# Adjacency laid out by keys on the host, its epsilon folded into the product, expert numbers in PSUM, and VectorE adding the residual

## What was changed

The host lays out the adjacency by keys, so that a contiguous load brings the transposed tile; the transposes, their evacuation and the tile adjT go. The product becomes one operation, (adjacency + epsilon) times exponentials. The numbers 0 to 7 are copied once to a free stretch of psX and read there by the one-hot. The sum that finds row positions writes integers at once. The q and k projection and its evacuations move one step later, the output transposes and the normalisation one step earlier. The identity matmul of the residual goes; VectorE adds the projection to x1 where ScalarE copied it.

```diff
 # load (SyncE), at the head of a turn; before: after s_ap, two batches ahead
+                if has(b, 1, NB):
+                    _, q = use(i, par, 1)
+                    ge_apart(sp, s_mul, GR * b)
+                    src = adj_t[b + 1] if isinstance(b, int) else adj_t[ds(b + 1, 1)].rearrange("o p k -> (o p) k")
+                    sp.dma_start(adj_in[:, q, :], src).then_inc(s_adjin[q], DMA)
...
 # ScalarE
-                    if m == 1 and has(b, 2, NB):
+                    if m == 2 and has(b, 2, NB):
                         act.wait_ge(s_qkp, b + 3)
                         ge(act, s_parts, b + 2)
                         s.activation(qk[:, :], psQ[:, :], ACT.Copy).then_inc(s_qf, 1)
...
-                    if m == 2 and has(b, 2, NB):
+                    if m == 3 and has(b, 2, NB):
                         h, q = use(i, par, 2)
                         ge(act, s_store[q], DMA * h)
                         s.activation(part_of(q, 0), halves(psQ), ACT.Copy).then_inc(s_qk, 1)
...
-                    if m == 5 and has(b, -1, NB):
-                        ge_apart(act, s_y, b)
-                        s.activation(x1[:, tile_span((b - 1) * NC, NC)], psR[:, N:2 * N], ACT.Copy).then_inc(s_res, 1)
...
-                    if m == 6 and has(b, 1, NB):
-                        _, q = use(i, par, 1)
-                        act.wait_ge(s_ap, b + 2)
-                        ge(act, s_mul, GR * b)
-                        s.activation(adjT[:, q, :, :], psQ[:, :].rearrange("p (c k) -> p c k", c=NC),
-                                     ACT.Identity, bias=adj_eps[:, 0:1]).then_inc(s_a, 1)
...
 # VectorE
+                v.tensor_copy(psX[:, N:N + E], iota_e[:, :]).then_inc(s_wts, 1)     # once
...
-                            link.count(v.tensor_reduce(posf[:, :, :], possel[:, :, :, :], AX.X, ALU.add))
-                        v.tensor_copy(posi[:, qe, :], posf[:, :, :].rearrange("p c s -> p (c s)")).then_inc(s_pos, 1)
+                            v.tensor_reduce(posi[:, qe, :].rearrange("p (c s) -> p c s", c=NC), possel[:, :, :, :],
+                                            AX.X, ALU.add).then_inc(s_pos, 1)
...
 # reciprocal: from the end of step 2 to ahead of its product; `on`: from ahead of the product of step 3 to the end of step 2
...
                     if m == 6 and tail:
+                        ge_apart(dve, s_y, b)
+                        ge(dve, s_xb, b)
+                        mine = x1[:, tile_span((b - 1) * NC, NC)]
+                        v.tensor_tensor(mine, psR[:, N:2 * N], mine, ALU.add).then_inc(s_res, 1)
                         ge_apart(dve, s_res, b)
...
-                        v.tensor_tensor(pT[:, m % 4, :].rearrange("p (j c q) -> p j c q", j=2, c=NC),
-                                        psT[:, m % 2, :].rearrange("p (j c q) -> p j c q", j=2, c=NC),
-                                        adjT[:, par, :, qc * P:(qc + 1) * P].unsqueeze(1)
-                                        .broadcast_to([P, 2, NC, P]), ALU.mult).then_inc(s_mul, 1)
+                        v.scalar_tensor_tensor(out=pT[:, m % 4, :].rearrange("p (j k) -> p j k", j=2),
+                                               in0=adj_in[:, par, qc * N:(qc + 1) * N].unsqueeze(1)
+                                               .broadcast_to([P, 2, N]), scalar=ADJ_EPS,
+                                               in1=psT[:, m % 2, :].rearrange("p (j k) -> p j k", j=2),
+                                               op0=ALU.add, op1=ALU.mult).then_inc(s_mul, 1)
...
-                            onehot[:, :, :, :], iota_e[:, :].unsqueeze(1).unsqueeze(1).broadcast_to([P, NC, SLOTS, E]),
+                            onehot[:, :, :, :], psX[:, N:N + E].unsqueeze(1).unsqueeze(1).broadcast_to([P, NC, SLOTS, E]),
...
 # TensorE: the projection of q and k
-                    if m == 1 and has(b, 2, NB):
+                    if m == 2 and has(b, 2, NB):
                         _, q = use(i, par, 2)
                         pe.wait_ge(s_xT, b + 3)
-                        ge(pe, s_a, b + 1)
+                        ge(pe, s_qk, b + 2)
...
 # the output transposes
-                    if m == 2 and has(b, -1, NB):
+                    if m == 1 and has(b, -1, NB):
...
-                        t_.matmul(y, onT[:, c * P:(c + 1) * P], wT[:, 3, :], start=True, stop=False)
-                        ins = t_.matmul(y, ident[:, :], x1[:, tile_span((b - 1) * NC + c, 1)],
-                                        start=False, stop=True)
+                        ins = t_.matmul(y, onT[:, c * P:(c + 1) * P], wT[:, 3, :], start=True, stop=True)
...
-                    if m == 6 and has(b, 1, NB):
-                        for c in range(NC):
-                            for c0 in range(NC):
-                                ins = t_.transpose(psQ[:, c * N + c0 * P:c * N + (c0 + 1) * P],
-                                                   adj_in[:, q, c0 * N + c * P:c0 * N + (c + 1) * P], ident[:, :])
```

More of the change, by code:

```diff
@@ L110, in __call__, with adj_moe_kernel @@
         return (self.word >> (3 * (u + off + 1))) & 7
-def adj_moe_kernel(nc, x, adj, Wq, Wk, Wv, Wo, bo, Wg, bg, W1t, b1t, W2t, b2, out):
+def adj_moe_kernel(nc, x, adj_t, Wq, Wk, Wv, Wo, bo, Wg, bg, W1t, b1t, W2t, b2, out):
     NB, N, D = x.shape
@@ L139, in adj_moe_kernel @@
     x_v = x.rearrange("b (c p) d -> b p c d", p=P)
-    adj_v = adj.rearrange("b (c p) k -> b p c k", p=P)
     out_v = out[0:T].rearrange("(b c p) d -> b p c d", c=NC, p=P)
@@ L195, in adj_moe_kernel @@
         vaug = sb("vaug", [P, 2, NC, HEADS, VW])
-        adjT = sb("adjT", [P, 2, NC, N])
         nmax = sb("nmax", [P, 4, 2])
@@ L219, in adj_moe_kernel @@
         possel = sb("possel", [P, NC, SLOTS, E])
-        posf = sb("posf", [P, NC, SLOTS])
         posi = sb("posi", [P, 2, NC * SLOTS], U32)
@@ L279, in adj_moe_kernel @@
         s_v = sem("s_v")
-        s_ap = sem("s_ap")
-        s_a = sem("s_a")
         s_s = sem("s_s")
@@ L422, in body @@
                     small_weights()
+                if has(b, 1, NB):
[3 more added lines that the diff above has]
+                    sp.dma_start(adj_in[:, q, :], src).then_inc(s_adjin[q], DMA)
                 if has(b, 2, NB):
                     h, q = use(i, par, 2)
-                    ge_apart(sp, s_ap, b + 1)
-                    sp.dma_start(chunks(adj_in[:, q, :]), batch_of(adj_v, b + 2)).then_inc(s_adjin[q], DMA)
                     ge_apart(sp, s_parts, b + 3)
@@ L495, in _ @@
                                  base=0, pattern=[[-1, P]], channel_multiplier=1))
+            link.count(g.iota(iota_e[:, :], pattern=[[1, E]], base=0, channel_multiplier=0,
+                              allow_small_or_imprecise_dtypes=True))
             link.count(g.memset(neg_half[:, :], -0.5))
@@ L510, in later_constants @@
                                   base=T, channel_multiplier=1))
-                for tile, step, n in ((iota_e, 1, E), (base, CAP, E), (ebase, CAP, E), (iota_t, 1, NTILES)):
+                for tile, step, n in ((base, CAP, E), (ebase, CAP, E), (iota_t, 1, NTILES)):
                     link.count(g.iota(tile[:, :], pattern=[[step, n]], base=0, channel_multiplier=0,
@@ L633, in body @@
                         ins.then_inc(s_x2, 1)
-                    if m == 1 and has(b, 2, NB):
-                        act.wait_ge(s_qkp, b + 3)
-                        ge(act, s_parts, b + 2)
-                        s.activation(qk[:, :], psQ[:, :], ACT.Copy).then_inc(s_qf, 1)
                     if m == 2 and has(b, -2, NB):
@@ L641, in body @@
                     if m == 2 and has(b, 2, NB):
+                        act.wait_ge(s_qkp, b + 3)
+                        ge(act, s_parts, b + 2)
+                        s.activation(qk[:, :], psQ[:, :], ACT.Copy).then_inc(s_qf, 1)
+                    if m == 3 and has(b, -1, NB):
+                        act.wait_ge(s_ontp, b)
+                        s.activation(onT[:, :], psR[:, 0:N], ACT.Copy).then_inc(s_ont, 1)
+                    if m == 3 and has(b, 2, NB):
                         h, q = use(i, par, 2)
@@ L644, in body @@
                         s.activation(part_of(q, 0), halves(psQ), ACT.Copy).then_inc(s_qk, 1)
-                    if m == 3 and has(b, -1, NB):
-                        act.wait_ge(s_ontp, b)
-                        s.activation(onT[:, :], psR[:, 0:N], ACT.Copy).then_inc(s_ont, 1)
                     if m == 4 and has(b, -2, NB):
@@ L754, in body @@
                         link.after()
-                        link.count(v.tensor_reduce(posf[:, :, :], possel[:, :, :, :], AX.X, ALU.add))
                         link.count(v.tensor_tensor(rows[:, qe, :, 1, D + 1:D + 2], rows[:, qe, :, 0, D + 1:D + 2],
                                                    egap[:, :].unsqueeze(2), ALU.mult))
[L758 to L762, removed]
+                    if m == 2 and tail:
+                        dve.wait_ge(s_otp, b)
+                        link.count(v.reciprocal(rec[:, :].unsqueeze(2),
```

(46 more changed lines are left out.)

## The program it belongs to

```python
# x: 32 batches x 256 tokens x 128; 8 heads of 16; 8 experts, hidden 512, 2 per token
xl = layernorm(x); q, k, v = heads(xl @ Wq.T), heads(xl @ Wk.T), heads(xl @ Wv.T)
scores = q @ k.T / sqrt(16) + log(adj + 1e-6)
x = x + (softmax(scores) @ v) @ Wo.T + bo
xl = layernorm(x); top2 = top_k(xl @ Wg.T + bg, 2)
x = x + sum over e in top2 of prob_e * (relu(xl @ W1[e].T + b1[e]) @ W2[e].T + b2[e])
```

## Baseline

| | |
|---|---|
| Median of 3 runs | 808.41 us (807.80 to 808.79) |
| Profiled execution | 807.96 us, span 806.2 us, mean granted clock 0.971 |
| Busy in the span | PE 708.1, DVE 594.3, ACT 592.4, POOL 569.4 us |
| Busy from 50 to 450 us | PE 364.24, DVE 363.51, ACT 339.72, POOL 295.84 us of 400, clock 1.00 |
| Two successive q and k projections (L985) start at | 251.04 and 265.55 us |
| In that turn, one-hot on DVE (L820) | 259.33 us, for 0.68 us |
| In that turn, first subtraction on POOL (L563) | 258.80 us, for 1.16 us |

### Its profile

How to read it: one execution, slowest core, us unless ns; L and a number is a source line. 1 busy time by engine, 2 the same in 40 slices (tenths; PEclk the granted TensorE clock), 3 DMA queues, 4 the chain that set the end, 5 groups by cost and what they waited for, 6 DMA issues and landing times.

```text
span 806.2 us, 29397 instructions
## 1 busy us (share of the span) xinstructions
PE 708.1 (88%) x7313; PEld 619.1 (77%) x7314; DVE 594.3 (74%) x1915; ACT 592.4 (73%) x1571; POOL 569.4 (71%) x707
## 2 busy tenths in 40 slices
PE   3599989989899899898998996399999999999994
PEld 1477777777777777777777774299999999999993
DVE  1478998989989999899998995366666555565552
ACT  3468888888888888888888884277777777677762
POOL 5635777877778777777787745376878778778685
PEclk9989999999999999999999997599999999999997
DMA  2956746455464564544645551244445444444453
GB/s 69 209 146 159 207 119 161 113 141 153 117 151 123 135 159 114 144 133 122 170 102 151 162 152 41 70 58 68 66 61 70 64 64 68 63 68 65 62 69 30
DMA packets 109764, 88.68 MB, mean 110 GB/s; under 512 B 12440, under 2 KB 99104, under 8 KB 109728
## 3 DMA queue, kind: packets, MB, share of 16 engines
q1 hardware_dynamic: 85056, 68.95, 33.0%
q0 software_dynamic: 24096, 19.03, 17.0%
q10 hardware_dynamic: 576, 0.27, 0.1%
HBM read 51.87 MB, written 36.32 MB: 109 GB/s over the span
## 4 chain that ended last, share of the span: by engine, by line
PE 57%; DVE 13%; issue 12%; DMA 6%; ACT 5%; POOL 3%; DVEq 2%; POOLq 1%; SPq 1%; ACTq 0%
PE psO L954 8%; PE psS L1086 7%; PE psT L1086 6%; PE psR L1098 6%; PE psQ L1098 6%; PE psT L939 5%; DVE pT L785 5%; PE psQ L985 4%; PE psS L930 4%; DMA out<-yw,xr 4%; ACT ex L611 3%; PE psR L992 2%; DVE onehot L820 2%; PE psR L1021 2%; PE psR L1012 2%
## 5 line engine op out<-in xcount | busy, mean ns | idle before, releaser
L591 POOL DMA_INDIRECT out<-yw,xr x136 | 211.7, 1557 | 76.7 <-DVE yw L904 39.6
L611 ACT ACTIVATE ex<-psS,nmax 128x256 f32<-128x256 f32 x512 | 214.5, 471 | 63.2 <-DVE nmax L750 52.7
L750 DVE TENSOR_REDUCE nmax<-psS 128x2 f32<-128x512 f32 x256 | 174.8, 683 | 53.3 <-PE psS L930 53.0
L542 POOL DMA_INDIRECT routed_rows<-rows,posi x128 | 127.1, 993 | 74.7 <-DVE posi L793 42.8
L785 DVE TENSOR_TENSOR pT<-psT,adjT 128x512 f32<-128x512 f32 x256 | 173.3, 677 | 0.6 <-PE psT L939 0.6
L939 PE MATMUL psT<-ident,ex 128*128 128x128 f32 x1024 | 155.8, 274 | 0.0
L892 DVE TENSOR_SCALAR hT<-psT,b1T 128x128 f32<-128x128 f32 x272 | 82.9, 346 | 97.0 <-PE psT L1086 96.2
L939 PEld LDWEIGHTS psT<-ident,ex 128*128 128x128 f32 x1024 | 121.4, 142 | 3.7
L930 PE MATMUL psS<-kp,qp 96*128 96x256 bf16 x512 | 99.7, 276 | 13.1 <-DMA kp<-qk_parts 11.7
L702 ACT ACTIVATE hT<-psS,b1T 128x128 f32<-128x128 f32 x272 | 83.7, 358 | 14.6 <-issue 12.2
L954 PE MATMUL psO<-pT,vaug 128*32 128x128 f32 x2048 | 82.9, 280 | 11.5 <-DVE pT L785 11.5
(11 more groups left out here) (139 smaller groups left out, 1209.3 us busy)
## 6 DMA issues: line engine op xcount, KB each, us to landing
qk_parts<-parts SPq DMA_DIRECT2D x32, 384.0 KB, 2.7
xr<-routed_rows SPq DMA_DIRECT2D x136, 65.0 KB, 1.9
adj_in<-in_adj SPq DMA_DIRECT2D x32, 256.0 KB, 3.4
qp<-qk_parts SPq DMA_DIRECT2D x32, 192.0 KB
kp<-qk_parts SPq DMA_DIRECT2D x32, 192.0 KB
xin<-in_x SPq DMA_DIRECT2D x32, 128.0 KB, 3.2
qp<-qk_parts SPq DMA_DIRECT2D x32, 128.0 KB
kp<-qk_parts SPq DMA_DIRECT2D x32, 128.0 KB
```

The lines of the kernel that those rows point to most:

```text
L542: g.indirect_dma_start(xs, bass.IndirectOffsetOnAxis(ap=posi[:, q, k:k + 1], axis=0), rows[:, q, c, s, :], None).then_inc(s_sc[q], DMA)
L591: g.indirect_dma_start(out, bass.IndirectOffsetOnAxis(ap=xr[:, v, D:D + 1].bitcast(U32), axis=0), yw[:, v, :], None, compute_op=ALU.add).t ...
L611: ins = s.activation(ex[:, m % 2, j * N:(j + 1) * N], psS[:, m % 2, j * N:(j + 1) * N], ACT.Exp, bias=nmax[:, m % 4, j:j + 1])
L750: v.tensor_reduce(nmax[:, (m + 2) % 4, :], psS[:, m % 2, :].rearrange("p (j k) -> p j k", j=2), AX.X, ALU.max, negate=True).then_inc(s_max, 1)
```

## Forecast, written ahead of the run

The prediction took no engine as full: a chain of waits alternating between TensorE and VectorE bounds each 14.5 us batch. VectorE's terms about cancel; 0.7 us from TensorE's half times 32 batches, 22 us, gives 786 us, range 773 to 802 us.

## On the chip

Faster: a run takes 3.3% less time than it did.

The changed kernel took 781.89 us (779.8 to 782.11, 4 runs), the kernel before 808.6 us in the same session: a ratio of 0.9666, 95% interval 0.9652 to 0.968. That is 26.7 us, or 0.83 us for each of the 32 batches. The profiled execution has a span of 780.2 us at the same mean granted clock as before, 0.971. The last batch's addition of 1 (to the exponential of the gap between the two gate values) starts at 506.4 us before and at 479.4 us after, so the difference arises in the first stage.

What follows compares the result with a forecast made beforehand.

Steps and rivals of the forecast that it cites:

- the part of each of 32 batches in which TensorE sets the pace: First half of an attention batch, where the chain of waits runs through TensorE; claimed to shorten by say 0.7 us.
- 0.6 to 1.0 us: Range claimed for what remains to be gained per batch in the TensorE half; 0.7 us was taken.
- the other parts, which were to cancel on VectorE: On VectorE, 0.49 us saved on the one-hot and 0.41 us added by the residual were to about cancel.
- TensorE's 0.7 us before the projection: TensorE's wait per batch for the evacuated transpose ahead of the q and k projection; most of 0.7 us should go.
- VectorE's 0.3 us before the reciprocal: VectorE's wait ahead of the reciprocal; 0.3 us should go with the output transposes one step earlier.
- the 1.4 us of TensorE work: Adjacency transposes, 0.66 us, and residual matmuls, 0.78 us, taken from TensorE; only part lies on the chain of waits.
- the one-hot would save 0.49 us by its PSUM operand: VectorE's expert one-hot, 678 ns in the steady stretch and 185 ns at the end, escapes GpSimd's hold-up: 0.49 us less.
- the prediction's way to the other side: Waits reappear at the next scores, GpSimd still holds an operation, the add lengthens VectorE's half: 821 us; chance of slower 0.09.
- The reading that it takes two SBUF operands to be held: VectorE's one-hot was read as held up behind GpSimd for its two SBUF operands, 678 against 185 ns.
- the residual add costs VectorE 0.41 us: The residual add, shaped like the normalising product, costs 0.41 us in the VectorE half of each batch.
- the fused product nothing: VectorE's product with the adjacency and epsilon fused in should take as long as the plain one.
- the term set against the one-hot: The 0.41 us residual add in VectorE's half of a batch, about cancelling the one-hot's 0.49 us saving.

## Review

### Why the prediction was right

The main cause is the order of the steps. With the steps of the projection and of the output transposes moved, the reciprocal and normalisation with the latter, and nothing else changed, the kernel took 787.05 us, 22.5 us less than before; with everything else changed and those steps put back it took 804.51 us, against 781.89 us for the whole change. The forecast was 786 us (773 to 802), from 0.7 us off the part of each of 32 batches in which TensorE sets the pace, 22 us: the removed waits and a share of the removed work. The moved steps alone measure 22.5 / 32 = 0.70 us a batch and the whole change 26.7 / 32 = 0.83 us. That the first figure meets the forecast so closely is partly luck: 0.7 was picked from 0.6 to 1.0 us, and the other parts, which were to cancel on VectorE, gave 5.0 us with the steps put back (804.51 us against 809.53 us in that session). Of these 5.0 us the adjacency alone gave none, and the rest was not taken apart. One saving stands in no term of the forecast: the conversion of the row positions, 152 ns a batch on VectorE before, which is gone.

- **That TensorE's 0.7 us before the projection, and VectorE's 0.3 us before the reciprocal, would go: right, but moving the projection alone does not bring it.** The projection was waiting for a tile that ScalarE had just moved, and everything behind it in TensorE's list waited too. Moved alone, the projection found its operand ready, but the kernel reached only 799.96 us: the output transposes then stood behind it, and VectorE's wait for them grew from 6.5 to 15.6 us in 300 us. In the change the transposes, whose operand is ready earlier, fill the place that it leaves; moved alone they were not tried. With both moved, in the changed kernel, VectorE's idle time fell from 1.3 to 0.55 us a batch.
- **That only part of the 1.4 us of TensorE work would count: right.** The adjacency laid out by the host alone, which takes 0.66 us of transposes from TensorE and 0.68 us from ScalarE in each batch, gave 811.2 us, a ratio of 1.0027 to the kernel before. All parts except the moved steps together gave 0.6%.
- **That the one-hot would save 0.49 us by its PSUM operand: right of the operand, wrong in the sum.** With the steps put back and all else changed, the one-hot read its numbers from PSUM in the old order and took 184 instead of 678 ns, although it ran from 257.43 to 257.61 us, inside GpSimd's first large subtraction (257.12 to 258.28 us); no other operation of VectorE took the time over: the addition of 1, a small operation of the routing (two numbers a partition), took 158 ns there. But the moved steps alone, with the numbers still in SBUF, brought the one-hot to 191 ns too: it then starts just before that subtraction (246.69 against 246.75 us). So in the whole change the PSUM operand has next to nothing left to save, and the moved steps bring another operation into GpSimd's way. That addition took 694 ns with the moved steps alone and 554 ns in the changed kernel instead of 152 ns: 0.40 us more a batch, which no term of the forecast had. One part of the prediction's way to the other side, that GpSimd holds another operation, thus came true, and the gain stood all the same. The timeline of the changed kernel shows how the addition ends with GpSimd's third subtraction (247.01 + 1.16 = 248.17, and 247.70 + 0.50 = 248.20 us):

```profile
247.01 1.16 POOL L566 TENSOR_TENSOR parts<-rest,parts 128x512 bf16<-128x512 f32 x1
...
247.70 0.50 DVE L771 TENSOR_SCALAR den<-egap 128x2 f32<-128x2 f32 x1
```

  The reading that it takes two SBUF operands to be held was too narrow: this operation has one. The Trainium skill, "SBUF — State Buffer", section "Who interferes with whom", says that a VectorE instruction with two SBUF inputs contends with a GpSimd one that reads SBUF, that one in a two-port mode, which tensor_scalar can enter, contends with GpSimd too, and that whichever issues first has the shared ports for its whole instruction. The traces agree for the large subtraction, with 678 ns for the one-hot and 554 ns for the addition; whether the addition ran in such a mode no run shows. They do not agree for a small GpSimd operation: a VectorE product with both inputs in SBUF took 0.18 us inside a power of 128x2 on GpSimd.
- **That the residual add costs VectorE 0.41 us and the fused product nothing: right in size.** They take 413 ns, and 666 instead of 676 ns. That the add lengthens the batch, the term set against the one-hot, was neither shown nor refuted: with the residual back on TensorE and ScalarE the changed kernel took 784.67 us, not less, but the addition of 1 rose to 828 ns there and TensorE had its matmuls again. VectorE's work stayed about the same, as forecast (13.2 us a batch before, 13.1 us after), though by more terms: besides the one-hot and the residual add, the conversion of the row positions went and the addition of 1 grew.
- **What stops the gain at 13.7 us a batch the prediction did not see, and it stays open.** In the changed kernel the chain of waits no longer alternates between TensorE and VectorE. It runs from the reloaded parts of k through the scores and VectorE's short operations to GpSimd, and through the store of the next parts back to their reload (start and length in us):

```profile
239.95 4.15 DMA kp<-qk_parts
244.10 0.12 issue
244.22 0.40 PE psS L930 x2
...
250.17 0.16 DVE posi L791
250.36 0.78 issue
251.14 1.08 POOL routed_rows L543
...
260.70 1.17 POOL parts L566
262.05 2.74 DMA qk_parts<-parts
...
267.29 4.29 DMA kp<-qk_parts
```

  From one landing on this chain (244.10 us) to the next (271.58 us) it is 27.5 us for two batches, 13.7 us each, the pace of the kernel; scores wait for the parts 7.0 us in 22 batches, where before no such wait stood in this stretch. But that this loop sets the pace is only read from the chain, and no run shortened it. With the residual back on TensorE and ScalarE the scores waited 0.2 us for the parts, the chain from 240 to 270 us went through TensorE and VectorE again with the held addition of 1 on it, and a batch still took 13.71 us. With the addition of 1 moved out of GpSimd's way that operation was 0.39 us shorter in each batch, and the kernel took 785.94 us, no less. So the loop may be one of several limits near 13.7 us; which of them would give way is not shown.

### What to carry to other kernels

When engines run lists in order, look first for the operation that waits for something written just before it, and put in its place one whose operand is already there; moving the waiting one alone can pass the wait to whatever now stands behind it. Busy time taken from an engine that is 91% busy can be worth nothing if it is not in front of the wait that ends last. When a hold-up between two engines goes because the timing has changed, look at the same engine's other short operations for the place where another one comes in; an operand moved to PSUM ended it here without that.

### What the runs showed of the hardware

A VectorE operation of two fp32 numbers a partition, SBUF to SBUF, took 152 ns alone and, in three kernels, between 554 and 828 ns on average when it met GpSimd's 128x512 subtractions (about 1,160 ns), until that had ended; a one-hot with both inputs in SBUF went from 185 to 678 ns in the same way, and with one of them in PSUM it took 184 ns inside the same subtraction. Not each GpSimd operation holds it: in the changed kernel the product of one-hot and positions, both in SBUF, took 0.18 us at 248.71 us inside a power of 128x2 on GpSimd that ran from 248.45 to 249.16 us.
